# Grouped attention layer: head outputs added in SBUF before one output projection, k and half of q projected in other slots

## The diff under test

`nv` gets zero columns around each head's 8 columns, and `weigh` reads, for repetition p, a window of 32 columns shifted by 8p: the output of repetition p lands in rows 8p to 8p+7 of each head's 32 and is zero in the others. VectorE adds the four outputs in SBUF (`no_sum`: copy, then three additions); ScalarE makes one high part and GpSimd one low part of the sum; one set of three matmuls projects it with the plain `wo`. `wv` is projected without padding (32 columns for 128), and the grouped layer's weights are loaded in two blocks for three. In the slot table nk moves from f - 6 to f - 11 (f is the group's first slot; for the first group it stays at f - 4), the second half of nq from f - 1 to f + 2, and ny one slot later except in the last group.

```diff
-TLAG, OLAG, YLAG = 2, 7, 2
+TLAG, OLAG, YLAG, NYLAG = 2, 7, 2, 3
+VPAD = P // KV - RD
...
-        put(f - (6 if ng else 4), "nk", ng)
-        put(f - 1, "nq", ng, 1)
+        put(f - (11 if ng else 4), "nk", ng)
+        put(f + 2, "nq", ng, 1)
         put(weigh_at("n", ng, 0) - 3, "nv", ng)
-        put(weigh_at("n", ng, REP - 1) + YLAG, "ny", ng)
+        put(weigh_at("n", ng, REP - 1) + (NYLAG if ng < NG - 1 else YLAG), "ny", ng)
...
+NSUM = {weigh_at("n", ng, REP - 1) + 2: ng for ng in range(NG)}
...
-        nv = sb("nv", [P, NB, P])
-        no_hl = sb("no_hl", [P, REP, 2, NT], F32R)
+        nv = sb("nv", [P, NB, KV, 2 * VPAD + RD])
+        no_sum = sb("no_sum", [P, NT])
+        no_hl = sb("no_hl", [P, 2, NT], F32R)
...
+            def n_lower(ng):
+                pool.wait_ge(no_hi, ng + 1)
+                pool.tensor_tensor(no_hl[:, 1, :], no_sum[:, :], no_hl[:, 0, :].bitcast(F32), ALU.subtract)\
+                    .then_inc(no_lo, 1)
...
-                        mm = three(bank_of("nv", ng)[:, b * P:(b + 1) * P],
+                        of = slice(k * KV * RD, (k + 1) * KV * RD)
+                        mm = three(bank_of("nv", ng)[:, b * KV * RD:(b + 1) * KV * RD],
...
-                pe.wait_ge(o_lo, O_NTH["n", ng, REP - 1] + 1)
-                for r in range(REP):
-                    mm = three(bank_of("ny", ng)[:, 0:NT], (nw_hl[:, 0, 8 + r, :], nw_hl[:, 1, 8 + r, :]),
-                               (no_hl[:, r, 0, :], no_hl[:, r, 1, :]), r == 0, r == REP - 1)
-                mm.then_inc(made, 1)
+                pe.wait_ge(no_lo, ng + 1)
+                three(bank_of("ny", ng)[:, 0:NT], (nw_hl[:, 0, 7, :], nw_hl[:, 1, 7, :]),
+                      (no_hl[:, 0, :], no_hl[:, 1, :]), True, True).then_inc(made, 1)
...
-                                           nv[:, b, 32 * h:32 * h + 32], probsT[:, (first + b) % PTR, :, h, :],
+                                           nv[:, b, h, VPAD - RD * p:VPAD - RD * p + 32],
+                                           probsT[:, (first + b) % PTR, :, h, :],
...
+            def n_upper(ng):
+                act.wait_ge(o_lo, O_NTH["n", ng, REP - 1] + 1)
+                if ng:
+                    wait_made(act, "ny", ng - 1)
+                act.activation(no_hl[:, 0, :], no_sum[:, :], ACT.Copy).then_inc(no_hi, 1)
...
             def o_lower(kind, s, p):
...
+                dve.wait_ge(o_ready, O_NTH[kind, s, p] + 1)
+                o = o_bank(kind, s, p)[:, 0:NT]
+                if p == 0:
+                    wait(dve, no_lo, s)
+                    dve.tensor_copy(no_sum[:, :], o).then_inc(o_lo, 1)
                 else:
-                    dve.tensor_tensor(no_hl[:, p, 1, :], o_bank(kind, s, p)[:, 0:NT], no_hl[:, p, 0, :].bitcast(F32),
-                                      ALU.subtract).then_inc(o_lo, 1)
+                    dve.wait_ge(o_lo, O_NTH[kind, s, p - 1] + 1)
+                    dve.tensor_tensor(no_sum[:, :], o, no_sum[:, :], ALU.add).then_inc(o_lo, 1)
```

More of the change, by code:

```diff
@@ L157, in raw_table @@
         items += [(16 * (g - 1) + 5 + 2 * k, "c", g, k) for k in range(KT)]
-    items += [(20 + 4 * i, "n", i) for i in range(3)]
+    items += [(20 + 4 * i, "n", i) for i in range(2)]
     for layer in range(1, WIDE):
@@ L186 @@
 Y_NTH = numbered(("y",))
-O_NTH = {}
+O_NTH, WO_NTH = {}, {}
 for _n in sorted(UNITS):
@@ L190 @@
         O_NTH[_unit] = len(O_NTH)
+        if _unit[0] == "w":
+            WO_NTH[_unit] = len(WO_NTH)
+NSUM = {weigh_at("n", ng, REP - 1) + 2: ng for ng in range(NG)}
 def xs_slot(ws):
@@ L250, in build_program @@
         flags_sb = sb("flags_sb", [P, 2])
-        nw_hl = sb("nw_hl", [P, 2, 12, P], F32R)
+        nw_hl = sb("nw_hl", [P, 2, 8, P], F32R)
         nk = sb("nk", [P, 2, KV, NT], F32R)
@@ L290, in build_program @@
         o_ready, o_hi, o_lo = sem("o_ready"), sem("o_hi"), sem("o_lo")
+        no_hi, no_lo = sem("no_hi"), sem("no_lo")
         made, nh_hi, used = sem("made"), sem("nh_hi"), [sem(f"used{i}") for i in range(PRING)]
@@ L454, in _ @@
             pool.memset(nk[:, :, :, :].bitcast(F32), 0.0).then_inc(cleared, 1)
+            pool.memset(nv[:, :, :, :], 0.0).then_inc(cleared, 1)
             def lower(j):
@@ L501, in _ @@
                         lower(j)
+                if n in NSUM:
+                    n_lower(NSUM[n])
                 if n in NSQ:
@@ L586, in nv_piece @@
                     for k in range(KT):
-                        mm = three(bank_of("nv", ng)[:, b * P:(b + 1) * P],
+                        of = slice(k * KV * RD, (k + 1) * KV * RD)
+                        mm = three(bank_of("nv", ng)[:, b * KV * RD:(b + 1) * KV * RD],
                                    (c_hl[:, 0, k, tok(ng * NB + b)], c_hl[:, 1, k, tok(ng * NB + b)]),
-                                   (nw_hl[:, 0, 6 + k, :], nw_hl[:, 1, 6 + k, :]), k == 0, k == KT - 1)
+                                   (nw_hl[:, 0, 6, of], nw_hl[:, 1, 6, of]), k == 0, k == KT - 1)
                 mm.then_inc(made, 1)
@@ L706, in _ @@
                         if of[0] == 0:
-                            for i in range(3):
+                            for i in range(2):
                                 wait_lower(pe, RAW_AT["n", i])
@@ L800, in nv_copy, with o_upper @@
                     act.wait_ge(o_ready, O_NTH["n", ng - 1, REP - 1] + 1)
[L801 to L809, removed]
-                else:
-                    if s:
-                        wait_made(act, "ny", s - 1)
-                    act.activation(no_hl[:, p, 0, :], o_bank(kind, s, p)[:, 0:NT], ACT.Copy).then_inc(o_hi, 1)
+                else:
+                    act.wait_ge(cleared, 2)
+                sign_used(act.activation(nv[:, :, :, VPAD:VPAD + RD], bank_of("nv", ng)[:, 0:NB * KV * RD]
+                                         .rearrange("p (b h d) -> p b h d", b=NB, h=KV), ACT.Copy), "nv", ng)
+            def o_upper(s, p):
+                act.wait_ge(o_ready, O_NTH["w", s, p] + 1)
+                if s or p > 1:
+                    act.wait_ge(y_ready, Y_NTH[("y", s, p - 2) if p > 1 else ("y", s - 1, p + 6)] + 1)
+                act.activation(o_hl[:, p % 2, 0, :], o_bank("w", s, p)[:, :], ACT.Copy).then_inc(o_hi, 1)
+            def n_upper(ng):
[3 more added lines that the diff above has]
+                act.activation(no_hl[:, 0, :], no_sum[:, :], ACT.Copy).then_inc(no_hi, 1)
             def t_copy(n):
@@ L837, in _ @@
             for n in range(FIRST - 5, LAST):
-                for unit in UNITS.get(n - 1, ()):
-                    o_upper(*unit)
+                for kind, s, p in UNITS.get(n - 1, ()):
+                    if kind == "w":
+                        o_upper(s, p)
+                if n in NSUM:
+                    n_upper(NSUM[n])
                 for piece in PIECES.get(n - 1, ()):
@@ L1015, in o_lower @@
             def o_lower(kind, s, p):
-                dve.wait_ge(o_hi, O_NTH[kind, s, p] + 1)
                 if kind == "w":
+                    dve.wait_ge(o_hi, WO_NTH[kind, s, p] + 1)
                     dve.tensor_tensor(o_hl[:, p % 2, 1, :], o_bank(kind, s, p)[:, :], o_hl[:, p % 2, 0, :].bitcast(F32),
                                       ALU.subtract).then_inc(o_lo, 1)
-                else:
-                    dve.tensor_tensor(no_hl[:, p, 1, :], o_bank(kind, s, p)[:, 0:NT], no_hl[:, p, 0, :].bitcast(F32),
-                                      ALU.subtract).then_inc(o_lo, 1)
+                    return
+                dve.wait_ge(o_ready, O_NTH[kind, s, p] + 1)
[3 more added lines that the diff above has]
+                    dve.tensor_copy(no_sum[:, :], o).then_inc(o_lo, 1)
+                else:
+                    dve.wait_ge(o_lo, O_NTH[kind, s, p - 1] + 1)
+                    dve.tensor_tensor(no_sum[:, :], o, no_sum[:, :], ALU.add).then_inc(o_lo, 1)
             row_step(dve.memset(sel[:, :, :].bitcast(F32), 0.0))
@@ L1109 @@
     nwq = a["L2_xattn_wq"].reshape(C, KV, REP, RD)
-    nwo = a["L2_xattn_wo"].reshape(KV, REP, RD, C)
     ctx = a["ctx_2048"].reshape(B * T, KT, P).transpose(2, 1, 0)
@@ L1129 @@
                 raws[j, :, r * P:(r + 1) * P] = spread(nwq[:, :, r].reshape(C, KV * RD), 4)
-        elif of[0] == 1:
+        else:
             for k in range(KT):
@@ L1133 @@
                 raws[j, :, k * P:(k + 1) * P] = spread(a["L2_xattn_wk"][part], 4)
-                raws[j, :, (KT + k) * P:(KT + k + 1) * P] = spread(a["L2_xattn_wv"][part], 1)
-        else:
-            for r in range(REP):
-                raws[j, :, r * C:(r + 1) * C] = spread(nwo[:, r].reshape(KV * RD, C).T, 1).T
+                raws[j, :, KT * P + k * KV * RD:KT * P + (k + 1) * KV * RD] = a["L2_xattn_wv"][part]
+            raws[j, :, 3 * P:4 * P] = a["L2_xattn_wo"]
     arrays = {
```

## What the kernel has to compute

```python
# layers 0, 1, 3
q, k, v = x @ Wq, ctx @ Wk, ctx @ Wv                     # 16 heads of 64
probs = softmax(q k^T / 8 + col_bias)                    # col_bias from masks and token indices
x = (probs v) @ Wo + bo + x
# layer 2
xn = x * rsqrt(mean(x * x) + 1e-5) * norm_w
q = (xn @ wq).reshape(B, T, 4, 4, 8)                     # 4 kv heads x 4 repetitions x 8
k, v = ctx @ wk, ctx @ wv                                # 4 heads of 8
probs = softmax(q k^T / sqrt(8))
x = x + (probs v).reshape(B, T, 128) @ wo
```

## The kernel as it stood

| | |
|---|---|
| median of 3 runs | 757.11 us (754.2 to 762.03) |
| profiled execution | 755.81 us, span 754.0 us |
| PE busy | 717.7 us (95%) |
| ACT busy | 619.1 us (82%) |
| DVE busy | 555.3 us (74%) |
| POOL busy | 354.7 us (47%) |
| granted TensorE clock, mean | 0.997 |
| 450 to 500 us: PE, ACT, DVE, POOL busy of 50 us | 46.41, 47.05, 43.84, 33.34 us |

### One profiled run, no edit

How to read it: one execution, slowest core, us unless ns; L and a number is a source line. 1 busy time by engine, 2 the same in 40 slices (tenths; PEclk the granted TensorE clock), 3 DMA queues, 4 the chain that set the end, 5 groups by cost and what they waited for, 6 DMA issues and landing times.

```text
span 754.0 us, 19274 instructions
## 1 busy us (share of the span) xinstructions
PE 717.7 (95%) x5805; PEld 569.8 (76%) x5805; DVE 555.3 (74%) x2563; ACT 619.1 (82%) x2572; POOL 354.7 (47%) x428
## 2 busy tenths in 40 slices
PE   6989999999999999999999999999999999899996
PEld 5777877778877777877777676778786877687774
DVE  6566676766766766676998888898979897667664
ACT  4987887877887877777998989998989898877774
POOL 5563543434654333434464757655454544333331
PEclk9999999999999999999999999999999999999999
DMA  7395665655676555535776788776677777745553
GB/s 219 106 271 168 186 189 174 188 160 180 217 226 208 179 162 162 168 127 175 218 242 195 236 263 248 216 231 215 205 230 220 214 219 229 211 156 169 169 168 126
DMA packets 182919, 147.88 MB, mean 196 GB/s; under 512 B 13632, under 2 KB 145824, under 8 KB 182816
## 3 DMA queue, kind: packets, MB, share of 16 engines
q1 hardware_dynamic: 182160, 146.59, 63.1%
q10 hardware_dynamic: 656, 0.06, 0.1%
HBM read 79.48 MB, written 67.11 MB: 194 GB/s over the span
## 4 chain that ended last, share of the span: by engine, by line
PE 69%; DVE 12%; ACT 7%; issue 7%; DMA 2%; SPq 1%; POOL 1%; ACTq 0%
PE ps_p L513 13%; PE ps_p L515 12%; PE ps_p L514 12%; PE ps_o L663 10%; PE ps_s L622 10%; ACT probs L833 5%; PE ps_y L513 4%; DVE probs L1007 3%; PE ps_y L514 2%; PE ps_y L515 2%; DVE ps_s L990 2%; DVE o_hl L1018 2%; PE ps_o L670 2%; PE ps_s L633 2%; DMA probsT<-blocks 1%
## 5 line engine op out<-in xcount | busy, mean ns | idle before, releaser
L833 ACT ACTIVATE probs<-ps_s,nmax 128x128 f32<-128x128 f32 x1024 | 367.9, 394 | 108.5 <-DVE nmax L990 94.4
L469 POOL TENSOR_TENSOR probs<-probs,rden 128x512 f32<-128x512 f32 x252 | 262.4, 1042 | 369.3 <-DVE rden L1001 367.8
L990 DVE CUSTOM_DVE_ANT_0 ps_s<-ps_s,bias 128x128 f32<-128x128 f32 x768 | 199.5, 322 | 112.5 <-issue 112.5
L833 ACT ACTIVATION_READ_ACCUMULATOR probs<-ps_s,nmax 128x1 f32 x1024 | 237.1, 234 | 0.0
L1007 DVE STREAM_TRANSPOSE probs<-probs 128x512 f32<-128x512 f32 x252 | 174.2, 691 | 1.4 <-POOL probs L469 1.4
L622 PEld LDWEIGHTS ps_s<-k_sb,q_sb 64*128 64x128 f32 x1536 | 93.3, 188 | 35.0 <-ACT probs L833 22.8
L663 PE MATMUL ps_o<-probsT,v_sb 128*64 128x128 f32 x1504 | 102.8, 279 | 13.8 <-issue 6.9
L622 PE MATMUL ps_s<-k_sb,q_sb 64*128 64x128 f32 x1536 | 111.6, 285 | 1.1 <-ACT probs L833 0.9
L990 DVE DVE_READ_ACCUMULATOR2_ANT nmax<- 128x1 f32 x768 | 108.2, 141 | 0.0
L663 PEld LDWEIGHTS ps_o<-probsT,v_sb 128*64 128x64 f32 x1504 | 80.7, 137 | 31.4 <-issue 18.0
L513 PE MATMUL ps_p<-c_hl,w_hl 128*128 128x512 f32 x192 | 78.6, 409 | 6.9 <-DVE nk L940 6.0
(11 more groups left out here) (123 smaller groups left out, 1143.8 us busy)
## 6 DMA issues: line engine op xcount, KB each, us to landing
blocks<-probs SPq DMA_DIRECT2D x252, 256.0 KB, 2.6
probsT<-blocks SPq DMA_DIRECT2D x504, 128.0 KB, 2.9
raw<-in_raws SPq DMA_DIRECT2D x29, 256.0 KB, 3.8
raw<-in_raws SPq DMA_DIRECT2D x24, 192.0 KB, 3.2
xT<-in_x SPq DMA_DIRECT2D x4, 256.0 KB, 4.4
out_x<-xT SPq DMA_DIRECT2D x4, 256.0 KB, 3.3
v_sb<-in_rows ACTq DMA_DIRECT2D x1, 49.5 KB, 3.2
tok_i<-in_tokens ACTq DMA_DIRECT2D x1, 1.5 KB, 2.9
```

The costliest lines, as they stand in the source:

```text
L469: pool.tensor_tensor(p, p, rden[:, n % 4, :].unsqueeze(1).unsqueeze(3).to_broadcast([P, NB32, 4, BL]), ALU.mult).then_inc(norm_done, 1)
L833: last = act.activation(dst, src, ACT.Exp, scale=scale, bias=nmax[:, n % 4, j:j + 1], accum_out=den[:, n % 4, j:j + 1])
L990: last = dve.tensor_tensor_reduce(sc, sc, bias[:, layer, :], 1.0, FAR, ALU.add, ALU.min, nmax[:, n % 4, j:j + 1])
```

## Measured

Run time stayed within half a per cent, down by 0.44%.

| | before | changed kernel |
|---|---|---|
| median of 20 runs, us | 757.55 (752.52 to 762.03) | 755.07 (748.48 to 757.36) |
| profiled execution, us | 755.81 (span 754.0) | 752.31 (span 750.4) |

The ratio is 0.9956, 95% interval 0.9937 to 0.9974: by this ratio 3.3 us faster, where 11 us were forecast, and the median lies just above the range of 738 to 755 us.

What follows compares the result with a forecast made beforehand. The prediction took TensorE, busy 95% of the span, to bound the kernel. Its terms: 757.1 - 8.6 (fewer matmuls) - 4.7 (k moved) + 2.4 (new chain) = 746.2 us; predicted 746 us, range 738 to 755.

Steps and rivals of the forecast that it cites:

- k's move: Mixed stretch, 350 to 700 us: projecting k five slots earlier gives VectorE room, saving 4.7 of TensorE's 7.0 us wait.
- Nine matmuls fewer per group: Grouped output projection on TensorE: three matmuls for twelve, 1.07 us less per group, 8.6 us over eight groups.
- v's projection with a quarter of its columns: Grouped v projection on TensorE: still twelve matmuls, pace set by loading weights, so nothing counted.
- The new chain VectorE, ScalarE, GpSimd: Before the grouped output projection: waiting on this chain, a slot later, may cost 0.3 us each, 2.4 us.
- The way to the other side: Mixed stretch: moved k and q wait for banks (16 us), new chain adds 4 us; 763.8 us; slower given 0.10.

## Review

### Why the prediction was wrong

The main cause: the change holds a gain and a loss. Adding the heads' outputs in SBUF and projecting once is worth 1.4% by itself (with k and q left at their old places the kernel took 748.27 us against 757.99 us, ratio 0.9861), and the moves of k and q take about two thirds of it back (whole change: ratio 0.9956). Of the moves, that of k costs more: putting k alone back gave 0.9891, putting q alone back 0.9941. The prediction had counted k's move as a gain of 4.7 us.

In what follows a step is two wide and two grouped slots; four steps make a group, and a step is named by what TensorE projects in it: the step with ny (the grouped output projection, and nv), the step with the first half of q (before the change also with k), the step with the mean (before the change also with the second half of q), and the fourth, into which k and the second half of q were moved. Together the four steps took 38.54 us before, 36.63 us with the sum alone and 37.70 us with the whole change.

**How the move of k costs.** The correction of k is four operations on 32 partitions each, 1.69 us of VectorE in a row. At its new place it stands in the step with ny, ahead of the minima of a wide slot, which ScalarE's exponentials wait for, and ScalarE works its list in order: behind those exponentials stand the high part of the sum and the copy of v, and TensorE's next projection of k for the wide layer needs the PSUM bank that v still holds. VectorE's last addition of the group's outputs comes later too, and the wide `weigh` waits for it, since both use one bank. Timelines of VectorE, ScalarE and TensorE in that step of the changed kernel (start us, us, instructions, idle time before and what ended it):

```profile
547.34 0.68 DVE L1031 STREAM_TRANSPOSE probs<-probs 128x512 f32<-128x512 f32 x1
547.94 1.69 DVE L964 TENSOR_TENSOR nk<-ps_p,nh 32x256 fp32r<-32x256 f32 x4
549.76 0.30 DVE L1014 CUSTOM_DVE_ANT_0 ps_s<-ps_s,bias 128x128 f32<-128x128 f32 x1
...
550.82 0.39 DVE L1052 TENSOR_TENSOR no_sum<-ps_o,no_sum 128x256 f32<-128x256 f32 x1
...
550.90 0.37 ACT L854 ACTIVATE probs<-ps_s,nmax 128x128 f32<-128x128 f32 x1 [1.75 <-DVE nmax L1014]
...
552.29 0.42 ACT L834 ACTIVATE no_hl<-no_sum 128x256 fp32r<-128x256 f32 x1
552.59 0.60 ACT L797 ACTIVATE v_sb<-ps_p 128x512 f32<-128x512 f32 x1
...
551.36 1.10 PE L680 MATMUL ps_o<-probsT,v_sb 128*64 128x128 f32 x16 [0.32 <-DVE no_sum L1052]
553.25 0.50 PE L531 MATMUL ps_p<-c_hl,w_hl 128*128 128x512 f32 x1 [0.80 <-ACT v_sb L797]
```

The same step with the sum alone, k at its old place:

```profile
545.68 0.68 DVE L1031 STREAM_TRANSPOSE probs<-probs 128x512 f32<-128x512 f32 x1
546.29 0.29 DVE L1014 CUSTOM_DVE_ANT_0 ps_s<-ps_s,bias 128x128 f32<-128x128 f32 x1
...
547.42 0.37 ACT L854 ACTIVATE probs<-ps_s,nmax 128x128 f32<-128x128 f32 x1 [0.15 <-DVE nmax L1014]
...
549.11 0.61 ACT L797 ACTIVATE v_sb<-ps_p 128x512 f32<-128x512 f32 x1
...
549.02 1.09 PE L680 MATMUL ps_o<-probsT,v_sb 128*64 128x128 f32 x16
550.05 0.50 PE L531 MATMUL ps_p<-c_hl,w_hl 128*128 128x512 f32 x1
```

With the sum alone the minima follow the transposition at once, ScalarE stands for 0.15 us and not 1.75 us, and TensorE doesn't wait. In the changed kernel TensorE's waits of 0.32 and 0.80 us add to 1.12 us and the step is longer by 11.12 - 9.87 = 1.25 us, so all that nine matmuls saved there (1.07 us) is gone. With three of the four operations of k's correction left out, at the new place, the step was 9.85 us and the wait for v's copy in the whole stretch fell from 5.3 to 0.4 us: it is the correction's time on VectorE that does it, and not the chain of the sum or the count of pieces in the PSUM banks.

Point by point:

- **Nine matmuls fewer per group, counted as 8.6 us: right.** With the sum alone the step with ny fell from 10.90 to 9.87 us, by 1.03 us where 1.07 us were counted. The whole kernel gained 10.5 us by its ratio (6.8 to 14.2 us by the interval). The sum takes copies off ScalarE as well (8 for 32), and TensorE's wait for k's correction fell from 7.0 to 3.8 us without any move.
- **v's projection with a quarter of its columns, counted as nothing: right.** Its matmuls followed each other by 0.105 us after and by 0.108 us before. That loading the weights sets this pace fits these numbers, but no run changed the load by itself.
- **The moved k gives back 4.7 us of the 7.0 us that TensorE waited for k's correction: this is the step of the prediction that failed, in sign.** The wait did go, from 7.0 to 1.0 us, but it was the visible end of 1.69 us of VectorE that something waited for at both places. At the new place the loss came through ScalarE, 5.3 us for the copy of v, and through the bank of the outputs, 2.6 us for VectorE's addition in the same steps. With the six matmuls of k moved too, into the fourth step, k's move costs 0.98 us per group beside the sum alone (1.07 us less in the step it left; 1.14, 0.70 and 0.21 us more in the steps with ny, the fourth and the mean). The prediction read the wait of TensorE alone and not what VectorE's list holds at the new place.
- **The move of q was not costed.** The sum of the prediction had no term for it. The move takes six matmuls (about 0.7 us) from the step with the mean, which got shorter by only 0.09 us (8.86 to 8.77 us, with k at its old place): TensorE now waits there for VectorE's addition, 4.3 us in seven groups where the sum alone had no such wait. It puts them into the fourth step, which grew from 8.40 to 8.79 us: 0.40 us per group in all, with 0.10 us in the step with ny. Such a share is read from the steps alone; in the times it is not clear of the noise (0.9941, interval 0.9920 to 0.9962, with q put back).
- **The new chain VectorE, ScalarE, GpSimd, counted as a cost of 2.4 us: too dear.** TensorE waited for GpSimd's part once in the changed kernel, 1.2 us, for the last group; the other seven had the later slot and no wait (us in total, times, longest, whole span):

```profile
PE ps_p L531 <- POOL no_hl L511: 1.2, 1, 1.2
```

- **The way to the other side (763.8 us) had the right kind of mechanism and the wrong place and price.** It foresaw that the old waits merely move, at 2 us per group for banks of the moved pieces themselves, and its sum took the 4.7 us off all the same; what waited was another piece, for v's bank, and the two moves together cost 37.70 - 36.63 = 1.07 us per group.

What is left open: by the last step with grouped slots the changed kernel's trace is 7.7 us ahead of the trace before, and the spans differ by 3.6 us. Two places behind the repeated steps take most of that away. In the last step with grouped slots (1.35 us longer) TensorE stands for 3.0 us in both kernels; behind that wait the granted clock is at 0.50 (1.2 GHz) in the changed kernel's trace and at 1.00 in the trace of before. Near the end TensorE waits for a transfer, 2.79 us in the changed kernel and 1.77 us before, and behind it the clock is again at 0.50 against 1.00; 2.6 us go there. Windows of TensorE in the changed kernel and then before (us, busy us, granted clock, DMA share, GB/s):

```profile
646.00:647.00 1.00, 0.00 (x0) 1.00 0.14 36
...
649.00:650.00 1.00, 1.00 (x12) 0.50 0.06 16
...
737.00:738.00 1.00, 1.00 (x5) 0.50 1.07 352
```

```profile
655.00:660.00 5.00, 3.93 (x31) 1.00 0.28 96
...
740.00:745.00 5.00, 4.68 (x59) 1.00 0.75 245
```

The traces of all five other variants took 10.7 to 12.0 us in the first of these steps and show a clock of 0.50 in both places, the moves without the sum too, so this is no mark of the sum. The mean granted clock ranged from 0.986 to 0.997 in the 20 runs of the changed kernel (median 0.989) and from 0.988 to 1.000 in 13 runs of before (median 0.992). At like clocks the change looks larger than 3.3 us: at 0.997 it took 748.48 and 749.53 us and the kernel before 755.48 to 756.8 us, at 0.995 753.13 us against 756.72 and 756.96 us, at 0.993 750.75 and 752.31 us against 756.74 to 758.2 us. That is an estimate of some 4 to 7 us, from runs of different sessions. So part of the gain seems to be hidden by a lower clock; whether the change brings that about was not tested. The comparison of the sum alone with the whole change doesn't hang on it: the runs of both had a median clock of 0.989.

### What to carry to other kernels

A wait of the bound engine for a helper names the helper's work, not the place where it hurts: before moving that work, read what stands behind it in the helper's list at the new place and which third engine waits for that. Change one thing and time it alone; here the new computation gave 1.4%, and the rescheduling that came with it took back two thirds. In a step in which TensorE then waits for another engine, taking six matmuls (0.7 us) away gained 0.09 us; in the step that took them over, q's six cost 0.39 us and k's six 0.70 us.

### What the runs showed of the hardware that was not expected

VectorE's operation on 32 partitions x 256 elements took 420 ns (median) and that on 128 partitions x 256 elements 408 ns from the same kind of source (425 ns for the subtraction of the kernel before, which has the same types), so four operations on a quarter of the partitions cost four times one on all. The Trainium skill, "VectorE: DVE Perf Modes", section "The TRN2 errata — SBUF-src ops pay a fixed extra latency per instruction", gives 120 cycles plus the elements per partition at 0.96 GHz for a PSUM source, with no term for partitions: an estimate of 392 ns, which the measured times bear out within 9%.
